# Token weights group by group, routing tables in bf16, and the value product in nine rounds, in a one-core transformer block

## The chip, the core and the metric

The kernel runs on one core of a Trainium2 chip: TensorE (PE) multiplies, VectorE (DVE), ScalarE (ACT) and GpSimd (POOL) work element by element, and SyncE (SP) starts transfers. Each engine runs its own instructions in order; they meet at semaphores. The metric is the device time of one execution in microseconds (us), lower is better.

## What is computed

2 x 1024 tokens of width 256 go through three parts, in fp32:

```python
h = tanh(x @ W1 + b1); energy = h @ W2 + b2
h = (x * softmax(energy, over an axis of length 1)).sum(that axis)   # token weights
h = h + attention(layernorm(h))     # 16 heads, low-rank q and kv, rotary part, causal
h = h + experts(layernorm(h))       # 8 experts, top 2, some experts mapped onto others
```

In the experts, logits give probabilities, the two largest are the choices, and an expert that is nobody's first choice may be replaced by a similar one.

## The kernel before

Everything is written in Bass with a hand-made order: one stream per engine, and semaphores between them. P is 128, a tile is 128 tokens (16 tiles), a group is 4 tiles or 512 tokens (4 groups, `NW`).

**`prepare`** (L79). Per group TensorE makes hidden units (L209), ScalarE the tanh (L265), TensorE the energies (L197, all groups into one bank `ps[2]`). After the last group VectorE subtracts the maximum (L300, L302), ScalarE takes the exponential of all 16 tiles (L267), VectorE divides (L304, L306). Then x is weighted: groups 0 and 1 by VectorE (L316), 2 and 3 by GpSimd (L184), `POOL_WEIGHTS`. The rest follows the list `PREPARE`, which every engine walks: `sums` (mean and variance, L322 to L327), `norm` (Sqrt on ScalarE, L272, normalized tiles on VectorE, L333), `turn` (transposes, L226, copied by ScalarE, L277), `rank` (low-rank kv and q products, L239, L246), `rms`, `stack` (L255 to L356).

**`attention`** (L422). 32 heads, in quads of four (`J`); two heads share a layout in which their rows sit side by side. Head h's scores (L590 to L594, keys by queries) are made beside the maxima of head h+1 (L569 to L573), one pair of chunks per event Y0 to Y11. ScalarE takes the exponential into `prob[:, u]` (L726), GpSimd masks the diagonal block (L759), VectorE reduces the maxima (L803, L806). `ORDERS` says for each head of a quad in what order the events stand, and all engines walk that list: Y and N scores and maxima, M turned maxima, V0 to V3 the value product, O the turned output, A and a the keys of the next pair, B and b its queries, P a projection of the next quad's tile with its rotary part on GpSimd (`arrange`, L481 to L488). Y0 and Y1 of a head stand at the end of the list of the head before, as N0 and N1.

`values(h, v)` (L621) walks the 12 steps u of `ST`, grouped by `VALUES`. Step u is one block of keys against up to four blocks of queries i, each of which goes to column group 32i of the array:

```python
for u in range(*VALUES[v]):
    c, kt, lo = ST[u]
    pe.wait_ge(exp_done, h * NS + u + 1)
    ...
    for i in range(lo // P, 4):
        last = pe.matmul(acc[32 * i:32 * i + 32, c * P:(c + 1) * P], vst[:, n % 2, kt, j, :],
                         prob[:, u, i * P:(i + 1) * P], start=(kt == 0), stop=(kt == 4 * c + i))
```

Near the diagonal a step has 3, 2 or 1 matmuls. A head has 36 matmuls in all, and each is two instructions in the trace, since the data is fp32. `prep` is one bank, used in turn by A, B and P; each waits until ScalarE's copies and VectorE's subtractions of the one before have read it (`prep_free`, L494).

**`experts`** (L893). The attention output is turned and multiplied (L1088) and added (L1306); second layer norm with statistics and normalized tiles on VectorE (L1313 to L1326); ScalarE writes the rows to memory (L1229, L1230) and copies the turned tiles (L1235). Logits: one product with 32 columns for all tokens (L1108), copied (L1280), turned back (L1115), and VectorE goes on at L1474. Routing: `largest` and `presence` find each choice and the count per expert, `ranks` (TensorE, L1125 to L1128) counts who stands ahead, `place` (VectorE, from L1359) gives each token a block and a place in it, `place_rows` writes one-hot rows (L1382), `block_columns` (L1387 to L1392) a table, and `table` (TensorE, L1135) multiplies them into lists of tokens and shares per block. `take_table` turns those into indices (L1402), with which GpSimd gathers rows (L1034). Then 46 blocks run through up (L1161), Silu, down (L1184): 23 of first choices, 23 of second ones, whose table (`table(1)`) is built inside the loop.

Of the kernel before, what the change touches and what calls it, by code (L numbers as in the profile page):

```python
# [17 lines left out]
BF16 = mybir.dt.bfloat16  # L18
# [4 lines left out]
P = 128  # L23
# [41 lines left out]
def three(pe, out, stat, mov, first=True, last=True):  # L65
# [7 lines left out]
POOL_WEIGHTS = 2  # L73
PREPARE = [(stage, int(n)) for stage, n in (event.split(":") for event in """
    sums:0 sums:1 norm:0 sums:2 norm:1 turn:0 sums:3 norm:2 turn:1 norm:3 rank:0 turn:2
    rank:1 rms:0 turn:3 rank:2 rms:1 stack:0 rank:3 rms:2 stack:1 rms:3 stack:2 stack:3""".split())]


def prepare(nc, d, k):  # L79

    with ExitStack() as ctx:
# [52 lines left out]
        with nc.Block() as block:  # L134
# [29 lines left out]
            def _(pool):  # L164
# [14 lines left out]

                for n in range(POOL_WEIGHTS, NW):  # L180
                    tiles = slice(4 * n, 4 * n + 4)
                    pool.wait_ge(x_in[n], 16)
                    pool.wait_ge(wt_ready, 1)
                    pool.tensor_tensor(k["h"][:, tiles, :], xin[:, tiles, :],  # L184
                                       wt[:, tiles].rearrange("p (t a) -> p t a", a=1).to_broadcast([P, 4, D]),
                                       ALU.mult).then_inc(h_weighted, 1)

# [5 lines left out]
            def energies(pe, n):  # L193
                pe.wait_ge(hid_ready, n + 1)
                for i in range(4):
                    t = 4 * n + i
                    last = pe.matmul(ps[2][:, t:t + 1], hid[:, n % 2, i * P:(i + 1) * P], w2[:], start=True, stop=True)  # L197
                last.then_inc(en_ps, 1)

            @block.tensor  # L200
            def _(pe):
# [15 lines left out]
                for stage, n in PREPARE:  # L217
                    if stage == "turn":

                        pe.wait_ge(xn_ready, 4 * n + 4)  # L220
                        for c in range(DC):
# [7 lines left out]
                    elif stage == "rank":  # L229
                        pe.wait_ge(xn_turned, DC * n + 2)  # L230

                        if n == 0:
                            pe.wait_ge(diff_ready, 1)
# [25 lines left out]
            def _(act):  # L259
                act.wait_ge(tok_w_in, 64)  # L260
                for n in range(NW):
# [4 lines left out]
                act.wait_ge(diff_ready, 1)  # L266
                act.activation(ex[:], de[:], ACT.Exp).then_inc(exp_ready, 1)  # L267
                for stage, n in PREPARE:
                    tiles = slice(4 * n, 4 * n + 4)
                    if stage == "norm":  # L270
# [23 lines left out]
            def _(dve):  # L294
                step = Chain(dve, dve_step)
                dve.memset(k["pmax"][:], LOWEST)

                dve.wait_ge(tok_w_in, 64)
                dve.wait_ge(en_ps, NW)
                step.did(dve.tensor_scalar(en[:], ps[2][:, 0:TT], b2[:, 0:1], None, ALU.add))  # L300
                step.settle()
                dve.tensor_tensor(de[:], en[:], en[:], ALU.subtract).then_inc(diff_ready, 1)  # L302
                dve.wait_ge(exp_ready, 1)
                step.did(dve.reciprocal(rs[:], ex[:]))  # L304
                step.settle()
                dve.tensor_tensor(wt[:], ex[:], rs[:], ALU.mult).then_inc(wt_ready, 1)  # L306
                dve.wait_ge(wt_ready, 1)
                dve.wait_ge(const_ready, 1)
                dve.wait_ge(low_w_in, 48)
                for stage, n in PREPARE:  # L310
                    tiles = slice(4 * n, 4 * n + 4)
                    if stage == "sums":
                        if n < POOL_WEIGHTS:
                            dve.wait_ge(x_in[n], 16)
                            for t in range(4 * n, 4 * n + 4):
                                step.did(dve.tensor_scalar(k["h"][:, t, :], xin[:, t, :], wt[:, t:t + 1], None, ALU.mult))  # L316
                            step.settle()
                        else:
                            dve.wait_ge(h_weighted, n - POOL_WEIGHTS + 1)

                        for t in range(4 * n, 4 * n + 4):
                            step.did(dve.bn_stats(stats[:, t, :], k["h"][:, t, :]))  # L322
                        step.settle()
                        for t in range(4 * n, 4 * n + 4):
                            step.did(dve.bn_aggr(mv[:, t, :], stats[:, t, :]))
# [567 lines left out]
def experts(nc, d, k):  # L893
    with ExitStack() as ctx:
# [84 lines left out]
        with nc.Block() as block:  # L979
# [89 lines left out]
            def _(pe):  # L1069
# [122 lines left out]
                for n in range(1, NW):  # L1192
                    turn(n)
# [387 lines left out]
```

## Time and profile before

| | us |
|---|---|
| median of 3 runs | 838.65 |
| lowest, highest | 836.39, 839.08 |
| profiled execution | 838.19 |
| its span, first to last instruction | 836.4 |

The profiled execution is what every row below comes from; its own time is 1.8 us above its span. A busy share is the share of the span in which an engine executed something. A row of the timeline has the start in us from the span's beginning, the busy us, engine, line, operation, output and inputs, and in brackets how long the engine had been idle and what released it. PEld is TensorE loading weights. A granted clock of 1.00 means 2.4 GHz, 0.50 means 1.2 GHz.

### The profile page before, as it was taken

To read this page: it belongs to the slowest core of one execution; us is meant where nothing else is said; L and a number is where in the kernel's file an instruction comes from. 1 tells how busy PE (TensorE), PEld (TensorE's weight loads), DVE (VectorE), ACT (ScalarE), POOL (GpSimd) and SP (SyncE) were. 2 spreads that over 40 slices of the span, in tenths; PEclk is the share of its full clock that TensorE was granted. 3 is DMA by queue.
4 is the path that set the end of the run, shared out by engine and by line. 5 is a ranking of instruction groups with operands and counts; after the bars stand their busy time and mean duration, and the time that the engine had idled before them with its cause. 6 is when DMAs were issued, how large, how long until landed. Compare 5 with 4: busy or idle time off the path is not lost. (4 is left out here: it accounts for less than half of the span.)

```text
span 836.4 us, 19090 instructions
## 1 busy us (share of the span) xinstructions
PE 740.5 (89%) x6704; PEld 563.4 (67%) x6704; DVE 458.4 (55%) x1387; ACT 360.3 (43%) x894; POOL 307.9 (37%) x659
## 2 busy tenths in 40 slices
PE   6296799999999999999999999999985699999990
PEld 3265578778777777777777777777773546666660
DVE  0936464774764765765765765777375542113341
ACT  1224055555554554554555555554432043443320
POOL 0200027327326326426416416512200174316774
PEclk9587589999999999999999999999996689999996
DMA  8100000000000000000000000000095076423331
GB/s 264 23 1 1 0 2 2 1 3 1 3 2 2 2 2 2 2 2 2 2 2 2 2 2 2 2 2 3 3 332 185 13 214 181 132 91 110 109 90 33
DMA packets 27641, 38.20 MB, mean 46 GB/s; under 512 B 7611, under 2 KB 20032, under 8 KB 27552
## 3 DMA queue, kind: packets, MB, share of 16 engines
q0 software_dynamic: 5888, 17.18, 7.3%
q1 hardware_dynamic: 17440, 15.61, 5.9%
q10 hardware_dynamic: 4224, 4.19, 1.4%
q8 instruction: 59, 0.97, 0.5%
q14 instruction: 30, 0.25, 0.1%
HBM read 27.67 MB, written 10.22 MB: 45 GB/s over the span
## 5 line engine op out<-in xcount | busy, mean ns | idle before, releaser
L726 ACT ACTIVATE prob<-sc 128x512 f32<-128x512 f32 (+3 forms) x384 | 176.0, 490 | 138.6 <-PE sc L594 126.3
L759 POOL TENSOR_SCALAR_AFFINE_SELECT prob<-prob 128x128 f32<-128x128 f32 x256 | 71.2, 295 | 267.1 <-ACT prob L726 265.0
L803 DVE CUSTOM_DVE_ANT_0 mxp<-mxp,mask_qk 128x512 f32<-128x512 f32 (+3 forms) x256 | 121.3, 513 | 54.8 <-PE mxp L573 54.4
L569 PE MATMUL mxp<-khi,qhi 48*128 48x512 f32 (+3 forms) x384 | 146.8, 382 | 3.1 <-DVE qlo L791 1.5
L590 PE MATMUL sc<-qhi,khi 50*128 50x512 f32 (+3 forms) x384 | 145.3, 378 | 1.9 <-DVE qhi L834 1.7
L573 PE MATMUL mxp<-khi,qlo 48*128 48x512 f32 (+3 forms) x384 | 134.3, 350 | 0.0
L571 PE MATMUL mxp<-klo,qhi 48*128 48x512 f32 (+3 forms) x384 | 134.1, 349 | 0.0
L592 PE MATMUL sc<-qlo,khi 48*128 48x512 f32 (+3 forms) x384 | 132.9, 346 | 0.0
L594 PE MATMUL sc<-qhi,klo 48*128 48x512 f32 (+3 forms) x384 | 132.3, 345 | 0.0
L806 DVE TENSOR_REDUCE pmax<-mxp 128x1 f32<-128x512 f32 x128 | 85.7, 686 | 39.1 <-PE mxp L573 38.8
L632 PE MATMUL acc<-prob,vst 128*32 128x128 f32 x2304 | 106.6, 277 | 0.0
L590 PEld LDWEIGHTS sc<-qhi,khi 50*128 50x128 f32 x384 | 71.1, 185 | 28.4 <-issue 22.7
L632 PEld LDWEIGHTS acc<-prob,vst 128*32 128x32 f32 x2304 | 77.1, 109 | 18.1 <-issue 12.3
L1161 PE MATMUL pc<-gu,yh 128*128 x184 | 88.4, 603 | 0.4 <-issue 0.4
L1034 POOL DMA_INDIRECT yb<-rows_y,gidx x46 | 44.7, 972 | 97.0 <-DVEq L1410 58.4
L569 PEld LDWEIGHTS mxp<-khi,qhi 48*128 48x128 f32 x384 | 72.6, 189 | 8.9 <-issue 4.6
L573 PEld LDWEIGHTS mxp<-khi,qlo 48*128 48x128 f32 x384 | 73.1, 190 | 5.0
L571 PEld LDWEIGHTS mxp<-klo,qhi 48*128 48x128 f32 x384 | 73.3, 191 | 4.1
L594 PEld LDWEIGHTS sc<-qhi,klo 48*128 48x128 f32 x384 | 72.3, 188 | 3.5
L592 PEld LDWEIGHTS sc<-qlo,khi 48*128 48x128 f32 x384 | 72.3, 188 | 1.5
L1450 DVE TENSOR_TENSOR att<-att,pc 128x256 f32<-128x256 f32 x46 | 19.3, 421 | 80.9 <-PE pc L1171 57.9
L481 POOL TENSOR_TENSOR roc<-raw,cos 128x256 f32<-128x256 f32 x56 | 40.9, 731 | 52.6 <-ACT vst L700 52.6
(229 smaller groups left out, 1318.7 us busy)
## 6 DMA issues: line engine op xcount, KB each, us to landing
gu<-in_guT SPq DMA_DIRECT2D x8, 512.0 KB, 7.4
rows_r<-att SPq DMA_DIRECT2D x23, 128.0 KB, 2.6
xT<-in_xT SPq DMA_DIRECT2D x4, 512.0 KB, 7.6
xin<-in_x SPq DMA_DIRECT2D x4, 512.0 KB, 10.4
dn<-in_dnT SPq DMA_DIRECT2D x8, 256.0 KB, 8.1
rows_y<-att ACTq DMA_DIRECT2D x4, 512.0 KB, 5.8
rows_y<-h ACTq DMA_DIRECT2D x4, 512.0 KB, 6.9
yb<-rows_y,gidx POOLq DMA_INDIRECT x46, 4.0
```

The costliest lines, as they stand in the source:

```text
L569: pe.matmul(out, qhi[own, r, q], khi[own, r, keys], start=True, stop=False)
L571: pe.matmul(out, qhi[own, r, q], klo[own, r, keys], start=False, stop=False)
L573: pe.matmul(out, qlo[own, r, q], khi[own, r, keys], start=False, stop=True).then_inc(max_ps, 1)
L590: pe.matmul(out, khi[more, r, key], qhi[more, r, q], start=True, stop=False)
L592: pe.matmul(out, khi[own, r, key], qlo[own, r, q], start=False, stop=False)
L594: pe.matmul(out, klo[own, r, key], qhi[own, r, q], start=False, stop=True).then_inc(score_ps, 1)
L632: last = pe.matmul(acc[32 * i:32 * i + 32, c * P:(c + 1) * P], vst[:, n % 2, kt, j, :], prob[:, u, i * P:(i + 1) * P], start=(kt == 0), st ...
L726: act.activation(prob[:, u, lo:W], sc[u % BANKS][:, lo:W], ACT.Exp, scale=SCALE).then_inc(exp_done, 1)
L759: pool.affine_select(out=block, in_=block, compare_op=ALU.is_ge, fill=0.0, base=0, pattern=[[1, P]], channel_multiplier=-1).then_inc(causa ...
L803: dve.tensor_tensor_reduce(out=chunk, in0=chunk, in1=mask_qk[:, W - w:W], scale=1.0, scalar=LOWEST, op0=ALU.add, op1=ALU.max, accum_out=ro ...
L806: dve.tensor_reduce(row, chunk, AX.X, ALU.max).then_inc(max_taken, 1)
L1161: last = pe.matmul(ps[i % 2][:], yh[:, i % 3, chunk], gu[:, bass.ds(e, 1), c, :], start=(c == 0), stop=(c == DC - 1))
```

## The change

**Opening.** Scores, exponential and weights are made per group, right behind that group's hidden units, each group with a bank of its own (`ps[2 + n]`). All weighting goes to ScalarE, tile by tile; GpSimd has none. Sums of groups 0 and 1 stand among these steps, and `PREPARE` is reordered:

```diff
-POOL_WEIGHTS = 2
-    sums:0 sums:1 norm:0 sums:2 norm:1 turn:0 sums:3 norm:2 turn:1 norm:3 rank:0 turn:2
-    rank:1 rms:0 turn:3 rank:2 rms:1 stack:0 rank:3 rms:2 stack:1 rms:3 stack:2 stack:3""".split())]
+    norm:0 sums:2 norm:1 weigh:3 sums:3 turn:0 norm:2 norm:3 rank:0 turn:1 rank:1 rms:0 turn:2 stack:0
+    rms:1 rank:2 turn:3 stack:1 rms:2 rank:3 stack:2 rms:3 stack:3""".split())]
...
+                    for t in range(4 * n, 4 * n + 4):
+                        act.activation(k["h"][:, t, :], xin[:, t, :], ACT.Copy, scale=wt[:, t:t + 1]).then_inc(h_weighted, 1)
```

ScalarE in the opening, before; `hid` is the tanh, `ex` the exponential, `sd` the deviation:

```order
L265 ACT_TABLE_LOAD
L265 ACTIVATE hid<-pa,b 128x512 x4
L267 ACTIVATE ex<-de 128x16
L272 ACT_TABLE_LOAD
L272 ACTIVATE sd<-ve 128x4 x2
L277 ACTIVATE xnT<-pa 128x512 x2
```

and of the change, where `h<-xin,wt` is the weighting:

```order
L255 ACTIVATE hid<-pa,b 128x512 x2
L260 ACTIVATE ex<-de 128x4
L267 ACTIVATE h<-xin,wt 128x256 x4
L255 ACTIVATE hid<-pa,b 128x512
L260 ACTIVATE ex<-de 128x4
L267 ACTIVATE h<-xin,wt 128x256 x4
L255 ACTIVATE hid<-pa,b 128x512
L260 ACTIVATE ex<-de 128x4
L267 ACTIVATE h<-xin,wt 128x256 x4
L260 ACTIVATE ex<-de 128x4
L287 ACT_TABLE_LOAD
L287 ACTIVATE sd<-ve 128x4 x2
```

The third and fourth tanh now stand behind the weighting of groups 0 and 1, and the Sqrt table behind three weighted groups.

**Value product.** The steps become nine rounds. In round r each of the four column groups w takes its own next product, `TURNS[w][r]`: first the blocks of query block w of the first half, then those of query block 3 - w of the second half. Round 0 needs step 0, round r step r+3 (`NEEDS`). The reversed half is put right in the division, which becomes two instructions:

```diff
-VALUES = ((0, 4), (4, 6), (6, 9), (9, NS))
+TURNS = [[(0, i, kt) for kt in range(i + 1)] + [(1, 3 - i, kt) for kt in range(8 - i)] for i in range(4)]
+VALUES = ((0, 3), (3, 5), (5, 8), (8, ROUNDS))
...
-    "Y2 M1 O0 A0 a0 Y3 Y4 Y5 B0 V0 b0 Y6 Y7 Y8 M0 P0 V1 A1 a1 Y9 Y10 Y11 B1 V2 b1 P1 V3 N0 N1",
-    "Y2 M1 P2 O0 Y3 Y4 Y5 P3 V0 Y6 Y7 Y8 M0 P4 V1 P5 Y9 Y10 Y11 P6 V2 P7 V3 N0 N1",
...
+    "Y2 M1 O0 A0 a0 Y3 Y4 Y5 B0 b0 Y6 Y7 Y8 M0 P0 V0 V1 A1 a1 Y9 Y10 Y11 P1 V2 V3 B1 b1 N0 N1",
+    "Y2 M1 P2 O0 Y3 Y4 Y5 P3 Y6 Y7 Y8 M0 P4 V0 V1 P5 Y9 Y10 Y11 P6 V2 P7 V3 N0 N1",
...
+                    for r in range(*VALUES[v]):
+                        pe.wait_ge(exp_done, h * NS + NEEDS[r] + 1)
+                        pe.wait_ge(causal, h * ND + sum(u <= NEEDS[r] for u in DIAGONAL))
+                        for w in range(4):
+                            c, i, kt = TURNS[w][r]
```

The third and fourth heads of a quad lose or move the same events (V0 behind M0, and B1 b1 behind V3 in the third). TensorE at the end of the first head of a quad, from Y11's last product to the next head's first, before; `qk` to `prep` is B1, `wkr`, `wqx`, `wkx` are the projection P1, `acc` the value product:

```order
L573 MATMUL mxp<-khi,qlo 128x128
L536 MATMUL prep<-ident,qk 114x128 x4
L632 MATMUL acc<-prob,vst 32x128 x12
L511 MATMUL prep<-wkr,xnT 128x128 x2
L512 MATMUL prep<-wqx,qc 128x192
L513 MATMUL prep<-wkx,kv 128x128
L632 MATMUL acc<-prob,vst 32x128 x6
L590 MATMUL sc<-qhi,khi 128x512
```

and of the change:

```order
L607 MATMUL mxp<-khi,qlo 128x128
L545 MATMUL prep<-wkr,xnT 128x128 x2
L546 MATMUL prep<-wqx,qc 128x192
L547 MATMUL prep<-wkx,kv 128x128
L665 MATMUL acc<-prob,vst 32x128 x16
L570 MATMUL prep<-ident,qk 114x128 x4
L624 MATMUL sc<-qhi,khi 128x512
```

The projection now stands first, V2 and V3 are one piece, and the turned queries come last, right ahead of the next head.

**Experts.** Normalized tiles of the second layer norm move to ScalarE (scale and bias per token). Logits are made per group with the tokens as the stationary side, so they need no copy and no turn. One-hot rows, ranks and tables are bf16, with numbers split so that each piece is exact: the token as row and tile number, the share in three parts with a table of its own:

```diff
-                    pe.matmul(out, before, f[:], start=True, stop=False)
+                    pe.matmul(out, before[:], f[:], start=True, stop=False)
...
+                def share_table(c, out):
+
+                    pe.wait_ge(wtab_ready, c + 1)
+                    for t in range(TT):
+                        last = pe.matmul(out[:, 0:3 * K_BLOCKS], place_hot[c][:, t, :], wtab[:, t].rearrange("p c b -> p (c b)"),
...
+                def share_columns(c):
...
+                    did(dve.tensor_copy(parts[0][:], WT[c][:]))
+                    did(dve.tensor_tensor(rest[:], WT[c][:], parts[0][:], ALU.subtract))
...
+                take_table(0, ps[7])
...
                 expert_map()
-                take_table(0, ps[7])
                 owners(0)
+                share_columns(0)
```

TensorE between the second layer norm and the ranks, before; `att` is turned, `gw` are the logit weights, `lgs` the copied logits:

```order
L1088 MATMUL pc<-wo,attT 128x256 x8
L1099 MATMUL pc<-ident,att 128x128 x24
L1108 MATMUL pc<-attT,gw 32x512 x8
L1115 MATMUL pc<-ident,lgs 128x128 x4
L1125 MATMUL pc<-r_f,mask_qk 128x128
```

and of the change:

```order
L1135 MATMUL pc<-wo,attT 128x256 x8
L1146 MATMUL pc<-ident,att 128x128 x8
L1156 MATMUL pc<-gw,attT 128x8 x8
L1146 MATMUL pc<-ident,att 128x128 x8
L1156 MATMUL pc<-gw,attT 128x8 x8
L1146 MATMUL pc<-ident,att 128x128 x8
L1156 MATMUL pc<-gw,attT 128x8 x16
L1167 MATMUL pc<-f,before 128x128
```

The logits of groups 0 and 1 now stand between the turns, those of 2 and 3 behind the last turn, and the four turns of the copied logits are gone. The two share tables stand in the loop behind up of block 0 and behind down of block 5.

## Rows read from the trace of the kernel before

**Rows 1.** The page, busy us of each engine and share of the span.

```profile
PE 740.5 (89%) x6704; PEld 563.4 (67%) x6704; DVE 458.4 (55%) x1387; ACT 360.3 (43%) x894; POOL 307.9 (37%) x659
```

**Rows 2.** Table by stage: stretch, busy us per engine, granted clock, DMA share, GB/s.

```profile
21.10:35.30 14.20, 0.02 (x1) 0.05 (x1) 13.46 (x36) 1.91 (x4) 6.01 (x4) 0.58 0.19 33
35.30:70.70 35.40, 27.79 (x128) 19.86 (x128) 18.39 (x61) 11.11 (x26) 0.00 (x1) 0.74 0.00 1
...
112.00:603.50 491.50, 476.02 (x5549) 378.76 (x5548) 317.44 (x954) 263.81 (x640) 204.80 (x533) 1.00 0.01 2
...
640.00:672.00 32.00, 18.12 (x104) 17.04 (x104) 17.88 (x64) 1.35 (x4) 4.87 (x5) 0.63 0.10 27
```

**Rows 3.** Timeline of the opening and of the preparation's end.

```profile
13.88 0.95 PE L197 MATMUL pa<-w,hid 128*128 128x1 f32 x8
...
21.92 1.28 ACT L272 ACT_TABLE_LOAD   x1
...
22.44 6.04 DVE L316 TENSOR_SCALAR h<-xin,wt 128x256 f32<-128x256 f32 x4
22.56 3.88 POOL L184 TENSOR_TENSOR h<-xin,wt 128x1024 f32<-128x1024 f32 x2 [20.24 <-DVE wt L306]
...
30.44 1.14 DVE L316 TENSOR_SCALAR h<-xin,wt 128x256 f32<-128x256 f32 x4
...
35.28 1.94 PE L226 MATMUL pa<-ident,xin 128*128 128x128 f32 x8 [14.18 <-DVE xin L333]
...
69.67 0.75 DVE L356 SCALAR_TENSOR_TENSOR kv<-kvhi,lowrow,pa 128x512 fp32r<-128x512 f32 x1 [1.18 <-ACT kvhi L291]
```

**Rows 4.** Timeline of TensorE, first rank step.

```profile
40.38 3.51 PE L239 MATMUL pa<-wkv,xnT 128*128 128x64 f32 x16
43.68 3.73 PE L246 MATMUL pa<-xnT,wq 128*128 128x512 f32 x4
```

**Rows 5.** Timeline of TensorE, first head of a quad, and the second's last group.

```profile
304.85 1.08 PE L632 MATMUL acc<-prob,vst 128*32 128x128 f32 x20
305.87 0.50 PE L590 MATMUL sc<-qhi,khi 50*128 50x512 f32 x1
...
309.74 0.65 PE L632 MATMUL acc<-prob,vst 128*32 128x128 f32 x16
310.57 0.65 PE L530 MATMUL prep<-ident,qk 128*114 128x128 f32 x4 [0.18 <-ACT vst L700]
...
315.09 0.68 PE L511 MATMUL prep<-wkr,xnT 128*128 128x128 f32 x4 [0.99 <-DVE qlo L791]
...
316.25 0.86 PE L632 MATMUL acc<-prob,vst 128*32 128x128 f32 x12
...
335.33 0.86 PE L632 MATMUL acc<-prob,vst 128*32 128x128 f32 x12
```

**Rows 6.** Timeline: queries' copy, masks in a second head, a score behind VectorE.

```profile
313.34 0.60 ACT L711 ACTIVATE qhi<-prep 114x512 fp32r<-114x512 f32 x1 [0.43 <-PE prep L536]
...
334.55 0.79 POOL L759 TENSOR_SCALAR_AFFINE_SELECT prob<-prob 128x128 f32<-128x128 f32 x3
...
353.81 0.50 PE L590 MATMUL sc<-qhi,khi 50*128 50x512 f32 x1 [0.21 <-DVE qhi L834]
```

**Rows 7.** Timeline of the routing.

```profile
633.89 1.08 ACT L1235 ACTIVATE attT<-pc 128x512 f32<-128x512 f32 x2 [1.52 <-PE pc L1099]
...
640.08 0.29 DVE L1475 TENSOR_REDUCE s_mx<-r_p 128x16 f32<-128x128 f32 x1
...
644.65 5.04 PE L1127 MATMUL pc<-r_f,mask_qk 128*128 128x120 f32 x30
...
650.01 0.17 DVE L1359 COPY v_tot<-pc 128x8 f32<-128x8 f32 x1 [2.90 <-PE pc L1128]
...
657.58 7.10 PE L1135 MATMUL pc<-tab,attT 128*128 128x69 f32 x32 [3.88 <-DVEq L1393]
...
690.61 3.70 PE L1135 MATMUL pc<-tab,attT 128*128 128x92 f32 x32
```

More of the change, by code:

```diff
@@ L178, in _ @@
                 pool.sem_inc(const_ready, 1)
[L180 to L186, printed above, removed]
                 step.did(pool.memset(k["vst"][:], 0.0))
@@ L195, in energies @@
                 for i in range(4):
-                    t = 4 * n + i
-                    last = pe.matmul(ps[2][:, t:t + 1], hid[:, n % 2, i * P:(i + 1) * P], w2[:], start=True, stop=True)
+                    last = pe.matmul(ps[2 + n][:, i:i + 1], hid[:, n % 2, i * P:(i + 1) * P], w2[:], start=True, stop=True)
                 last.then_inc(en_ps, 1)
@@ L259, in _, with hidden @@
             def _(act):
-                act.wait_ge(tok_w_in, 64)
-                for n in range(NW):
+                def hidden(n):
                     act.wait_ge(hid_ps, n + 1)
@@ L312, in _ @@
                     if stage == "sums":
[L313 to L325, printed above, removed]
-                        step.settle()
-                        dve.tensor_scalar(ve[:, tiles], mv[:, tiles, 1], 1e-5, None, ALU.add).then_inc(var_ready, 1)
+                        sums(n)
                     elif stage == "norm":
@@ L937, in experts @@
         sidx = sb("sidx", [P, K_BLOCKS], mybir.dt.uint32)
-        ones, before, places = (k["mask_qk"][:, i * P:(i + 1) * P] for i in range(3))
+        places_f, before_f, ones_f = (k["mask_qk"][:, i * P:(i + 1) * P] for i in range(3))
         iot = sb("iot", [P, E])
@@ L1008, in _ @@
                 step.did(pool.memset(M["lt"][:], 1.0))
-                step.did(pool.memset(ones, 1.0))
-                step.did(pool.memset(before, 1.0))
+                step.did(pool.memset(ones_f, 1.0))
+                step.did(pool.memset(before_f, 1.0))
                 step.settle()
@@ L1191, in _ @@
                 residual(3)
-                for n in range(1, NW):
-                    turn(n)
-                logits()
-                turn_logits()
+                turn(1)
+                logits(0)
+                turn(2)
+                logits(1)
+                turn(3)
+                logits(2)
+                logits(3)
                 ranks(0)
@@ L1223, in deviation, with normalized @@
                     act.activation(sd[:, 4 * n:4 * n + 4], ve[:, 4 * n:4 * n + 4], ACT.Sqrt).then_inc(sd_ready, 1)
+                def normalized(n):
+                    act.wait_ge(norm_ready, n + 1)
+                    if n == 0:
+                        act.wait_ge(at_turned, NW * DC)
+                    for t in range(4 * n, 4 * n + 4):
+                        act.activation(xn[:, t, :], h[:, t, :], ACT.Identity, scale=rstd[:, t:t + 1],
+                                       bias=nmr[:, t:t + 1]).then_inc(xn_ready, 1)
                 def take_tokens(n):
```

272 lines of the change are left out of this document (178 added, 94 removed), and 4 rows, old and new, of the table ORDERS.

## The prediction

> **What bounds the kernel now.** I read the page's busy shares first, then a table by stage, then each changed stage in order of time. The page says TensorE 89% of the span, VectorE 55%, ScalarE 43% [rows 1]. By stage the picture splits in three [rows 2]. In attention (112 to 603.5 us) TensorE is busy 476.0 of 491.5 us at a granted clock of 1.00, with VectorE at 317 and ScalarE at 264: whatever TensorE does less there comes off the span, unless a wait takes its place. In the preparation (35.3 to 70.7) it is busy 27.8 of 35.4 at 0.74, and in the routing (640 to 672) 18.1 of 32.0 at 0.63: these two are chains of short steps through several engines. The sum is made against the profiled execution, 838.19 us with a span of 836.4, 1.8 us outside; the median of the runs is 838.65, so half a microsecond more.
>
> **A. Opening.** Before, the energies are there at 21.1; weights for all tokens follow, then VectorE multiplies four tiles in 6.04 us while GpSimd does its own 3.88 of multiplying and then a memset. The same four instructions take 1.14 once GpSimd is done. The first turn stands at 35.28 and the last kv piece ends at 70.4 [rows 3]. After, group 0's energies are there at 14.8 (13.88 and 0.95, [rows 3]). Their small steps are known in size (about 0.2 each, with hand-offs 1.5 together), so ScalarE starts weighting at about 16.4. No row shows it scaling from SBUF. Its copy of 512 columns takes 1.08 for two [rows 7], so 0.54 bounds a tile of 256 from above; VectorE's 1.14 for four bounds it from below at 0.29. I take 0.40, 1.6 a group. Its in-order queue is then: weigh 0, tanh 2, exp 1, weigh 1, tanh 3, exp 2, weigh 2, exp 3, done at 25.3. The Sqrt table load (1.28, [rows 3]), which used to hide behind the multiplies, is now on the path: first deviation at 26.8, normalized group at 28.5, first turn at 28.6 instead of 35.28. TensorE goes straight into the first rank step (40.38 before, after two turns, 7.2 us at the low clock, [rows 4]): it ends at 38.5 instead of 47.2. From there 23.2 us were left; the new order has one more turn in it and puts each stack behind its rms round trip, so I take 25. The stage ends near 63.5: **-7**, between -3 (one more rank step at the low clock, +3.4) and -9.
> The Trainium skill (ScalarE: Activation LUTs, Rules for kernel authors) says to use VectorE, not ScalarE, for multiplications. The same page puts the table load at about 1283 ns, where the row has 1.28.
>
> **B. Value product.** One head runs 36 matmuls, each in two passes, into four column groups that work side by side. The rows name the rate: 20 instructions in four steps 1.08, 16 in two steps 0.65, 12 in three steps 0.86 [rows 5]. Time does not follow instructions (12 cost more than 16), it follows steps: 0.22 plus 0.1075 for each of two passes per step. Twelve steps are 24 passes, nine rounds 18: 6 x 0.1075 = 0.645 a head, x 32 = **-20.6**.
> Fewer groups: from the start of a group to the next operation are 1.02 (304.85 to 305.87, [rows 5]) for 8 passes worth 0.86: each insertion costs 0.15 more. Four heads had 14 insertions and have 9: 40 fewer, **-6.0**.
> The Trainium skill (TensorEngine Tiling (Array Packing), Key Properties) says that changing the tiling mode drains the engine. By that rule the saving goes with the number of insertions, and the 0.15 here agrees.
> Idle that goes: in the first head of a quad project 1 waited 0.99 for the low queries, and turning keys 0.18 for the projection's copies [rows 5]; a second 0.18 is in the next head. Project 1 now stands ahead of that turn, and five rounds cover the copies. 1.35 x 7 quads = **-9.4**.
> Waits that come: round r now needs step r+3, where a step needed only itself. (a) In the second head GpSimd finishes two rotary tiles before it masks steps 9 to 11: these masks run 334.55 to 335.34, and TensorE came to V3 at 335.33 [rows 5, 6], just in time. V2 now needs the masks of 9 and 10 and stands one projection (1.2) earlier; moving V0 away pulls GpSimd forward by only 1.02. I get 0.95 of waiting, x 7 = **+6.6**. (b) In heads 3 and 4 the last rounds stand right behind Y11 with its exponential and mask still to come: 0.1 and 0.25, x 8 = **+2.8**. (c) The turn of the next pair's queries moves behind V3, so ScalarE's copy (0.60, [rows 6]) and the subtraction behind it stand on VectorE's path ahead of the first maxima of the next head. TensorE already waits 0.21 for VectorE's maxima row two steps later [rows 6]. Following that queue I get 0.34 in one head and 0.1 in another, x 7 = **+3.1**. VectorE's division in two parts (+0.1 a head) lies beside TensorE's work; were that cover gone it would cost 3.
> Sum of B: **-23.5**, kept at **-23** because the last pair has less of it. Ends: -13 if each quad waits 1.3 more, -32 if (a) to (c) cost almost nothing.
>
> **C. Routing.** (1) Normalizing moves from VectorE to ScalarE, 16 tiles at 0.29 to 0.54 (0.45 with two operands, estimated between them), where ScalarE also issues the row writes and copies the turns. Its last copy ended at 634.97 [rows 7]; in order I get 636.5, **+1.5**. But the logits no longer wait for a pass of 32 columns, a copy and four turns, 634.97 to 640.08: eight small matmuls of the last group, 16 instructions at 0.12 (an energy, [rows 3]) to 0.22 (a rank, [rows 4]), about 2.8 with the hand-off: **-2.2**. (2) Ranks: 5.04 for 30 instructions [rows 7], 5.9 in all; VectorE stood waiting until 650.01. In bf16 each matmul is one pass: at the same price per instruction half, 2.9; VectorE itself arrives about 0.5 before that: **-2.9** (0 if bf16 costs what fp32 did, -3.4 at most). (3) Table 0: 7.10 for 32 instructions [rows 7]. Sixteen at the same price are 3.5, and I take 2.6, since a narrower weight may load faster: **-4.5** (0 to -6). (4) Two more small steps before the indices leave, **+0.4**; the one-hot writes of 128x1024 in bf16, 0 to -1.2, taken **-0.3**; the expert map and owners now follow the first indices, about 6 us, and the first gather takes 7, so only **+0.2**. (5) In the expert loop a share table is added, once at the low clock (+2.0) and once warm (+1.2), and table 1 falls from 3.70 to 1.3: **+0.8**. Sum **-7**, between -2 and -12.
>
> **Total**: 838.2 - 7 - 23 - 7 = **801 us**.
>
> **Rivals.** *Masks do not bite.* If the exponentials and masks keep ahead because everything else of the head moved forward, (a) to (c) shrink from 12.5 to about 4: 793. For it: GpSimd is busy only 205 of 491 us [rows 2]. Against: in that head its work is packed right before the masks [rows 6]. *ScalarE becomes the late engine* in the opening and the routing: at 0.54 a tile three groups in series add 2, sixteen normalized tiles 3, and a rank step at the low clock 3.4: 809. This is where the skill's rule on multiplications would bite. For it: it has the longest queue there. Against: it was idle for most of 21 to 35 us. *The value product gets no shorter*, because a pass is set by instructions after all or four different blocks load their weights slower: then 20.6 is not saved and 822 is left. Against: 16 instructions in two steps already ran at full width. *Slower*: the four column groups no longer run side by side once each takes another block, keys and half of the bank. With two of four at a time a pass costs 0.215: 18 x 0.215 - 2.58 = +1.29 a head, +41 in place of -20.6, 863. It decides from 0.17 us a pass, where B's loss eats A, C and the rest of B. Against: before, they already took four different blocks of prob.
>
> **Chances.** Forecast (797 to 806) 0.48; masks do not bite 0.22; ScalarE late 0.17; values no shorter 0.08; slower 0.03; no difference 0.02. About 0.3% (2.5 us) is what a measurement of this kernel can tell from no change. Faster 0.95, same 0.02, slower 0.03. The range takes in the forecast, the second rival with B's deeper end and the third: 789 to 815.
>
> **What would show it.** Right: first turn near 28.6 and attention beginning near 64; the value groups at 1.30 busy for 20 matmuls and 1.08 for 16; insertions nine to a quad; rank instructions halved, table 0 under 3.5. Wrong: a second head whose V2 waits more than 2 us on GpSimd's mask; a first turn after 31; the pass at more than 0.13; the last copies of the routing's turns more than 3 us after the last normalized tile. The forecast fails most easily in B's waits, since they hang on differences of a few tenths between four queues.

## The result and the profile after

The changed kernel takes 799.74 us (median of four runs, 798.01 to 801.42) against 838.15 before (now four runs, 836.39 to 839.08): a ratio of 0.954, 95% interval 0.951 to 0.958. The profiled execution took 801.07 us with a span of 799.3, so 37.1 us of span went. Medians and ranges are of all runs of a kernel; a ratio and its interval leave out runs more than 1.5% above the kernel's fastest, which only clock_held (800.97 and 804.5) and best_of_parts (792.3 and 792.4) below have. First the page's line of busy times, to be set beside [rows 1]: TensorE does 28 us less and is as full as before.

```profile
PE 712.8 (89%) x6714; PEld 541.9 (68%) x6714; DVE 452.3 (57%) x1442; ACT 374.2 (47%) x928; POOL 304.5 (38%) x657
```

The table by stage of the changed kernel (stretch and its length; busy us of TensorE, its weight loads, VectorE, ScalarE and GpSimd with instructions; granted clock; DMA share; GB/s) answers to [rows 2]. The preparation (27.2 to 61.5, before 35.3 to 70.7) stands 8 to 9 us earlier but is hardly shorter, 34.3 against 35.4, and as full as it was, 26.4 us of TensorE against 27.8: what went is the stretch ahead of it. The routing (613 to 636) lies wholly at the low level of the clock, 0.50, which is 1.2 GHz.

```profile
27.20:61.50 34.30, 26.44 (x128) 18.81 (x129) 18.18 (x61) 10.89 (x26) 0.03 (x1) 0.80 0.00 1
61.50:103.00 41.50, 33.38 (x148) 28.20 (x148) 23.43 (x76) 11.08 (x33) 2.85 (x5) 0.62 0.00 1
103.00:576.00 473.00, 456.97 (x5549) 362.66 (x5548) 314.20 (x985) 263.96 (x640) 204.39 (x533) 0.99 0.01 2
...
613.00:636.00 23.00, 5.03 (x56) 3.81 (x56) 19.22 (x72) 1.23 (x4) 4.97 (x5) 0.50 0.14 37
```

**Opening.** Timelines of the changed kernel, of ScalarE and of TensorE, against [rows 3, 4]: start, duration, engine and line, what it does, and in brackets the idle time ahead of it with what ended it.

```profile
15.61 1.71 ACT L267 ACTIVATE h<-xin,wt 128x256 f32<-128x256 f32 x4 [0.50 <-DVE wt L327]
...
23.80 1.28 ACT L287 ACT_TABLE_LOAD   x1
...
27.27 1.94 PE L218 MATMUL pa<-ident,xin 128*128 128x128 f32 x8 [5.41 <-DVE xin L363]
...
33.37 3.49 PE L236 MATMUL pa<-xnT,wq 128*128 128x512 f32 x4
...
61.51 1.19 PE L545 MATMUL prep<-wkr,xnT 128*128 128x128 f32 x4 [1.73 <-PEq L133]
```

ScalarE weights four tiles in 1.71, the first turn stands at 27.27 instead of 35.28, and attention's first product at 61.51 instead of 70.74 (of these 9.2 us, 0.65 is an earlier first transfer).

**Value product.** Timeline of TensorE at the value product of three heads of a quad, and the matmul line of the value product on the page (total us, mean ns, idle ahead of it), of the changed kernel and then of the kernel before, against [rows 5]:

```profile
299.40 1.08 PE L665 MATMUL acc<-prob,vst 128*32 128x128 f32 x32
...
303.23 0.62 PE L652 MATMUL mxp<-ident,qk 128*114 128x128 f32 x4 [0.39 <-DVE pmax L836]
...
311.96 1.30 PE L665 MATMUL acc<-prob,vst 128*32 128x128 f32 x40
...
318.19 0.68 PE L665 MATMUL acc<-prob,vst 128*32 128x128 f32 x16 [0.82 <-POOL prob L792]
...
332.06 1.40 PE L665 MATMUL acc<-prob,vst 128*32 128x128 f32 x32
```
```profile
L665 PE MATMUL acc<-prob,vst 128*32 128x128 f32 x2304 | 84.9, 278 | 6.2 <-POOL prob L792 5.8
```
```profile
L632 PE MATMUL acc<-prob,vst 128*32 128x128 f32 x2304 | 106.6, 277 | 0.0
```

Five rounds take 1.30, four take 1.08; the line went from 106.6 to 84.9, so 21.7 us of busy time went. The 1.40 at 332.06 is the same piece as the 1.08 at 299.40. I take its 0.32 more as waiting for exponentials and masks inside the piece, which no bracket shows; orders_tuned below bears this out for the fourth head. TensorE's waits in the changed kernel, then in the kernel before (total us, times, longest):

```profile
PE acc L665 <- POOL prob L792: 5.8, 7, 0.8
PE mxp L652 <- DVE pmax L836: 5.8, 15, 0.4
```
```profile
PE prep L511 <- DVE qlo L791: 7.0, 7, 1.0
PE prep L511 <- ACT vst L700: 1.3, 7, 0.2
PE prep L530 <- ACT vst L700: 1.3, 7, 0.2
```

Before, project 1 waited 7.0 for the low queries, a projection of the second head 1.3 for the copies, and the turn of keys 1.3 for the copies; these three, 9.6, are gone, and the two above came.

**Routing.** Timeline of the changed kernel, TensorE and VectorE, against [rows 7]:

```profile
606.34 6.83 PE L1156 MATMUL pc<-gw,attT 128*128 128x8 f32 x32
...
613.21 0.29 DVE L1576 TENSOR_REDUCE s_mx<-pc 128x16 f32<-128x128 f32 x1 [10.93 <-PE pc L1156]
...
617.48 1.02 PE L1169 MATMUL pc<-f,ones 128*128 128x120 bf16 x15
...
623.02 2.48 DVE L1460 TENSOR_TENSOR attT<-places,in 128x1024 bf16<-128x1024 bf16 x2
...
627.00 1.12 PE L1177 MATMUL pc<-tab,attT 128*128 128x69 bf16 x16 [6.05 <-DVEq L1472]
```

The sixteen table matmuls are 16 instructions in 1.12 where they were 32 in 7.10, the fifteen rank matmuls 15 in 1.02 where they were 30 in 5.04. But the last logits are 32 instructions (an fp32 matmul counts as two) of 0.21 each, 6.83 in a row behind the last turn.

The ledger of spans, by four points that each trace has: attention's first product, the first copy of an output in attention (what I call the ramp, attention's start, ends there, with head 0), the experts' first turn, and the end. All kernels but the first two are the experiments below; read a column down.

| kernel | opening | ramp | attention | rest | span |
|---|---|---|---|---|---|
| before | 70.7 | 56.1 | 478.2 | 231.3 | 836.4 |
| changed | 61.5 | 57.4 | 458.7 | 221.7 | 799.3 |
| opening_alone | 61.8 | 58.6 | 478.3 | 233.7 | 832.3 |
| attention_alone | 70.1 | 53.3 | 462.4 | 234.2 | 820.1 |
| routing_alone | 70.1 | 56.0 | 478.2 | 223.2 | 827.5 |
| rounds_only | 60.4 | 57.5 | 476.0 | 221.1 | 815.0 |
| orders_only | 61.4 | 58.0 | 467.3 | 223.1 | 809.8 |
| masks_earlier | 60.8 | 53.3 | 453.2 | 222.5 | 789.8 |
| low_queries_earlier | 61.4 | 57.2 | 458.7 | 221.7 | 799.1 |
| logits_in_one_pass | 59.9 | 55.2 | 458.8 | 220.2 | 794.2 |
| clock_held | 59.7 | 44.6 | 462.4 | 223.8 | 790.5 |
| weighting_on_vector | 63.0 | 58.3 | 458.9 | 223.1 | 803.3 |
| orders_tuned | 60.9 | 57.1 | 455.9 | 222.2 | 796.1 |
| best_of_parts | 61.4 | 55.4 | 453.2 | 220.7 | 790.7 |

### The profile page after: what moved, and what is told of

It is laid out like the page before. It is cut to its first block and busy times, and to the rows that moved or that the text cites. A ratio compares the mean times of both kernels' runs of the same rounds, so it can differ in the third digit from the quotient of the medians.

```text
span 799.3 us, 19238 instructions
## 1 busy us (share of the span) xinstructions
PE 712.8 (89%) x6714; PEld 541.9 (68%) x6714; DVE 452.3 (57%) x1442; ACT 374.2 (47%) x928; POOL 304.5 (38%) x657
## 5 line engine op out<-in xcount | busy, mean ns | idle before, releaser
L839 DVE TENSOR_REDUCE pmax<-mxp 128x1 f32<-128x512 f32 x128 | 84.0, 684 | 13.4 <-PE mxp L607 13.2
L665 PE MATMUL acc<-prob,vst 128*32 128x128 f32 x2304 | 84.9, 278 | 6.2 <-POOL prob L792 5.8
L665 PEld LDWEIGHTS acc<-prob,vst 128*32 128x32 f32 x2304 | 56.6, 109 | 24.5 <-issue 11.0
```

The costliest lines, as they stand in the source:

```text
L665: last = pe.matmul(acc[32 * w:32 * w + 32, c * P:(c + 1) * P], vst[:, n % 2, kt, j, :], prob[:, c * 4 + kt, i * P:(i + 1) * P], start=(kt ...
L839: dve.tensor_reduce(row, chunk, AX.X, ALU.max).then_inc(max_taken, 1)
```

## Experiments

### The three parts, each alone

The kernel before, with one of the three parts of the diff applied and nothing else:

```diff
-    sums:0 sums:1 norm:0 sums:2 norm:1 turn:0 sums:3 norm:2 turn:1 norm:3 rank:0 turn:2
+    norm:0 sums:2 norm:1 weigh:3 sums:3 turn:0 norm:2 norm:3 rank:0 turn:1 rank:1 rms:0 turn:2 stack:0
```

> The kernel before with the opening of the change alone (weights, weighting and sums group by group, weighting on ScalarE). If the three parts add up, the attention's first product stands near 61.5 us as in the changed kernel and the time falls by 8 to 9 us of 838.2, to about 829.5. Rival: part of the 9.2 us read there is not the opening's own but depends on what follows (a shift that attention gives back), then 832 or more. Prediction's term A: -7.

Measured: 833.26 (831.09 to 834.44) against 838.59, ratio 0.993, interval 0.990 to 0.997: -5.3, not -9, though clear of the scatter. The opening has its whole gain in the trace (61.8), but the ramp behind it is 2.5 longer and the rest 2.4. The granted clock says why. Windows of TensorE (stretch, length, busy us, clock), first of the kernel before, then of opening_alone, then of the changed kernel:

```profile
75.00:85.00 10.00, 6.51 (x51) 0.99 0.01 2
...
104.00:108.00 4.00, 4.00 (x18) 0.50 0.00 0
108.00:112.00 4.00, 4.00 (x24) 0.50 0.00 2
112.00:120.00 8.00, 8.00 (x89) 0.99 0.01 2
```
```profile
75.00:85.00 10.00, 5.74 (x20) 0.64 0.00 0
...
108.00:112.00 4.00, 4.00 (x44) 0.94 0.02 4
```
```profile
75.00:85.00 10.00, 5.74 (x20) 0.62 0.00 0
...
108.00:112.00 4.00, 4.00 (x21) 0.55 0.00 0
```

The stretch at 1.2 GHz begins some 7 us earlier with the earlier attention (near 85 before, near 77.5 in both others, by the clocks of 75 to 85), but ends at 108 in the one and near 111.6 in the other, against 112 before: more of the first head's work falls into it. In the rest, opening_alone had its fp32 ranks at 0.50 throughout, where the kernel before had part of them faster (5.04, [rows 7]; timeline of opening_alone):

```profile
646.16 6.41 PE L1157 MATMUL pc<-r_f,mask_qk 128*128 128x120 f32 x30
```

> The kernel before with the attention's part alone (nine rounds, merged groups, new orders, division in two parts). If the parts add up: -18.3, about 820. Prediction's term B: -23. If something of the opening or the routing had hidden a loss of attention, 822 or more. In the second head of a quad 0.8 us of waiting for GpSimd's masks, and 0.4 for VectorE's maxima in heads one and three.

Measured: 820.6 (819.17 to 821.84), ratio 0.978, interval 0.975 to 0.981: -18.0, as expected. The attention column fell by 15.8 only, since its last heads (576 on) ran at the low clock: their last output took 14.1 instead of 10.9, while the steady quads (four heads, from output to output) take 60.55, as in the changed kernel. The ramp fell by 2.8; the waits are those of the changed kernel, 5.8 for the masks and 5.8 for the maxima.

> The kernel before with the routing's part alone (bf16 pieces, logits by group, normalizing on ScalarE, shares later). If the parts add up: -9.6, about 828.5. Prediction's term C: -7. A rival gives 831 or more: that a part of the 9.6 comes from the kernel's other edits.

Measured: 827.85 (826.24 to 829.26), ratio 0.986, interval 0.983 to 0.990: -10.7 by the medians, and 8.1 in the rest column of the trace. Beside attention_alone and opening_alone, whose old routing took 234, the new one at 221.7 is worth 12. That bf16 matters more the more of the routing lies at 1.2 GHz is my reading of these four columns; no run changes the clock alone. The three medians sum to -34, against -38.4 measured together; 3 to 4 us of that is the low stretch at the end of attention_alone, which the changed kernel's profile does not have.

### Rounds without orders, orders without rounds

First the changed kernel with the old orders (two of the four lines shown), then the changed kernel with the old steps:

```diff
+    "Y2 M1 O0 A0 a0 Y3 Y4 Y5 B0 V0 b0 Y6 Y7 Y8 M0 P0 V1 A1 a1 Y9 Y10 Y11 B1 V2 b1 P1 V3 N0 N1",
+    "Y2 M1 P2 O0 Y3 Y4 Y5 P3 V0 Y6 Y7 Y8 M0 P4 V1 P5 Y9 Y10 Y11 P6 V2 P7 V3 N0 N1",
```
```diff
+VALUES = ((0, 4), (4, 6), (6, 9), (9, NS))
...
+                    for u in range(*VALUES[v]):
+                        c, kt, lo = ST[u]
```

> The changed kernel with the four orders of the kernel before: only the nine rounds are left of the attention's edit, the insertions (14 to four heads) and the places of the turns are the old ones. By the sum behind the prediction, passes alone give -20.6, and the merging and moving gives -6.0 - 9.4 + 12.5 = -2.9, so this kernel would be about 3 slower than the changed one, 803. Rival, that the waits cost less than the insertions and turns bring: 5 or more slower, 805 to 810. Rival, that the old orders were as good and the gain is of the passes alone: 800 or less. The busy time of the value product's line tells the price of a pass apart from the insertions.

Measured: 816.01 (815.13 to 817.17), ratio 0.973, interval 0.970 to 0.976. That is 16 slower than the changed kernel where I had 3; even the rival's 805 to 810 was too low. Timeline of its second head (the last row is the fourth head's V0) and its line on the page:

```profile
313.97 1.09 PE L665 MATMUL acc<-prob,vst 128*32 128x128 f32 x24
...
325.06 0.68 PE L665 MATMUL acc<-prob,vst 128*32 128x128 f32 x16 [1.23 <-POOL prob L792]
...
345.85 1.18 PE L665 MATMUL acc<-prob,vst 128*32 128x128 f32 x24
```
```profile
L665 PE MATMUL acc<-prob,vst 128*32 128x128 f32 x2304 | 94.7, 280 | 10.1 <-POOL prob L792 8.6
```

Three rounds are worth 0.86 (another head's V0 took just that); here the piece takes 1.09 and 1.18, which I put down to its place: V0 stands right behind Y5 (with one projection between in the second head), and its round 2 needs step 5. The busy time fell by 11.9 instead of 20.6, and 8.6 of waiting for masks ate most of the rest. Fewer passes are worth 2.2 us in the old places.

> The changed kernel with the twelve steps and the division of the kernel before: of attention's edit only the four orders are left (nine insertions to four heads, other places of the turns). With rounds_only this makes a square of four. Rounds alone shortened the attention stage by 0.8 us (534.35 to 533.51), rounds and orders together by 18.3. If the two add, the orders alone give 17.4 and this kernel has an attention stage of about 517, 801 in all. Rival: the two only pay together (rounds need later places, later places need rounds). By the rows, orders alone then give the 40 insertions (6.0) and the idle that left (9.4), less the waits for maxima (5.8), so about 10, an attention stage of 524 to 525, 808 in all; the value line's busy time would be 102 to 107, and the waits for GpSimd's masks near zero, since a step needs only its own mask.

Measured: 811.52 (808.1 to 811.85), ratio 0.966, interval 0.963 to 0.969. The page's line and the wait:

```profile
L663 PE MATMUL acc<-prob,vst 128*32 128x128 f32 x2304 | 99.7, 278 | 0.0
```
```profile
PE mxp L649 <- DVE pmax L834: 5.8, 15, 0.4
```

The attention column gives the square: from 478.2, rounds alone -2.2, orders alone -10.9, both -19.5. That would leave 6.4 us that come only together, but in orders_only the clock was low for 3.4 us near the end of the column (579 to 583). That is up to 1.7 of it by my estimate, half of the stretch, so the orders alone give -10.9 to -12.6, and 4.7 to 6.4 come only together. The steady quads, which no low stretch touches, favour the lower end: 63.4 before, 63.1 with the rounds, 61.5 with the orders, 60.5 with both, so 0.6 a quad, some 4 in seven, only together. The rival, that the two pay only together, is right in that, though the orders alone give somewhat more than its 10. The busy time fell by 6.9 with the same passes: 40 insertions fewer, 0.17 each, where I had 0.15. The Trainium skill (TensorEngine Tiling (Array Packing), Key Properties) says that a change of tiling mode drains the engine; by that rule the busy time falls with the insertions, and the 0.17 agrees; no run here shows a drain itself. The wait for the maxima is here as well, without any rounds: it belongs to the place of B1 and b1, and goes when these go back (low_queries_earlier, below).

### One wait at a time

First masks_earlier, then low_queries_earlier:

```diff
-    "Y2 M1 P2 O0 Y3 Y4 Y5 P3 Y6 Y7 Y8 M0 P4 V0 V1 P5 Y9 Y10 Y11 P6 V2 P7 V3 N0 N1",
+    "Y2 M1 P2 O0 Y3 Y4 Y5 P3 Y6 Y7 P4 Y8 M0 P5 V0 V1 Y9 Y10 Y11 P6 V2 P7 V3 N0 N1",
```
```diff
-    "Y2 M1 O0 A0 a0 Y3 Y4 Y5 B0 b0 Y6 Y7 Y8 M0 P0 V0 V1 A1 a1 Y9 Y10 Y11 P1 V2 V3 B1 b1 N0 N1",
+    "Y2 M1 O0 A0 a0 Y3 Y4 Y5 B0 b0 Y6 Y7 Y8 M0 P0 V0 V1 A1 a1 Y9 Y10 Y11 B1 V2 b1 V3 P1 N0 N1",
...
-    "Y2 M1 O0 A0 a0 Y3 Y4 Y5 B0 b0 Y6 Y7 Y8 M0 V0 V1 A1 a1 Y9 Y10 Y11 V2 V3 B1 b1 N0 N1",
+    "Y2 M1 O0 A0 a0 Y3 Y4 Y5 B0 b0 Y6 Y7 Y8 M0 V0 V1 A1 a1 Y9 Y10 Y11 B1 V2 b1 V3 N0 N1",
```

> The changed kernel with one line changed: in the second head the projections 4 and 5 stand one and three places earlier, so that GpSimd's rotary tile 5 is done before the masks of steps 9 to 11 are due. If these masks are what TensorE waits for (0.82 x 7 = 5.7), that wait goes and the time falls by 4 to 6, to about 795. Rival: what the wait hides is late as well (ScalarE's copies of the projections now stand ahead of the exponentials of steps 8 and 9), then 0 to 2 less and a new wait on ScalarE in its place.

Measured: 798.33 (791.58 to 801.64), ratio 0.952, interval 0.950 to 0.955. The wait is gone (page, below), nothing came in its place, and the attention column is 5.5 shorter. The medians of whole runs do not show it: the intervals overlap, and its runs lie 10 us apart, with mean granted clocks between 0.919 and 0.934. Runs at like clocks do: 795.9 and 796.6 at 0.926, where the changed kernel took 801.4 at 0.928 and low_queries_earlier, which is as fast as it, 802.2 at 0.926. The profiled run, the fastest, had its clock back at 102, the changed kernel's at 111.6; its shorter ramp is that, not the masks.

```profile
L665 PE MATMUL acc<-prob,vst 128*32 128x128 f32 x2304 | 83.7, 278 | 0.4
```

> The changed kernel with two lines changed: in the first and third head the turn of the next pair's second half of queries and VectorE's subtraction stand ahead of the last rounds again. If VectorE's backlog behind this subtraction makes TensorE wait 0.39 ahead of the turn of the maxima in the head after (15 times, 5.8 in all), seven or eight of these fall away, -3 (one head of a pair of each quad) to -5.8; rounds 5 to 8 come 0.6 later, so their own waiting inside the group (1.40 instead of 1.08 in the third head) goes too, up to -2.4. Rival: the projection that now follows the turn waits for the subtraction, 0.3 to 0.7 x 7, and eats it: no change.

Measured: 801.29 (799.97 to 803.14), ratio 0.955, interval 0.953 to 0.958: no change. The wait for the maxima left the list, the steady quad stayed at 60.6, and the projection behind the turn waits as much, as the rival had it (TensorE's waits in this kernel):

```profile
PE prep L545 <- DVE qlo L824: 5.4, 7, 0.8
```

> The changed kernel with the logits of the kernel before (a pass of 32 columns, a copy, four turns). Between the last copy of the turns and the softmax's first reduce stood 5.11 before and 6.03 now, where the prediction had 2.9. If the 32 small matmuls behind the last turn at the low clock (0.213 each) are what is long, this kernel is 0.5 to 1.5 faster than the changed one. Rival, the old form is as slow at this clock (its 8 passes of 512 columns double at the low clock, from 2.4 to 4 or more): 2 to 4 slower.

The edit puts the logits of the kernel before into the changed one:

```diff
-                        for c in range(DC):
-                            last = pe.matmul(ps[2][:, t * E:(t + 1) * E], yT[:, c, t * P:(t + 1) * P], gw[:, c, :],
+                    for c in range(DC):
+                        for n in range(NW):
+                            last = pe.matmul(ps[6][32 * n:32 * n + 32, :], gw[:, c, :], yT[:, c, n * W:(n + 1) * W],
```

Measured: 800.53 (795.95 to 801.44), ratio 0.954, interval 0.951 to 0.956. From the experts' first turn to the softmax's first reduce 34.5 instead of 35.6; the pass takes 3.64 at the low clock (timeline of TensorE), and the rest column is 1.5 shorter. A small gain that only the rows show.

```profile
603.11 3.64 PE L1157 MATMUL pc<-attT,gw 128*32 128x512 f32 x16 [1.03 <-ACT attT L1309]
```

> The changed kernel with three of the edits tried or priced here together: projections 4 and 5 earlier in the second head (masks_earlier), the logits in one pass (logits_in_one_pass), and in the fourth head the next head's first score step ahead of the last rounds, so that their exponentials and masks are done when TensorE comes (1.40 instead of 1.08 inside that group). If the steady quad was 59.75 with the first alone and the third gives 0.3 a quad, it is 59.4 here against 60.5; the stage behind attention loses 1.1 to 1.5. In all 8 to 10 less than the changed kernel at the same granted clocks, 790 to 793. Rival: the fourth head's maxima come late in its place, and the quad stays at 59.7 or more, 794 to 796.

Beside the orders of masks_earlier and the logits in one pass, the fourth head got `Y9 Y10 Y11 N0 V2 V3 N1`. Measured: 797.36 (789.4 to 799.05), ratio 0.949, interval 0.945 to 0.953. The fourth head's last piece takes 1.08 now, the third head's, unchanged, still 1.40: so the 0.32 in it was waiting for what N0 now leaves time for. Yet the steady quad is 59.7, as with the masks alone: the fourth head's output comes 0.8 later and the next head's is as much sooner. The rival was right on the quad; the median is 1.4 above its 794 to 796, and in the profiled execution attention's last stretch, from 565 on, ran at the low clock.

### Weighting on VectorE

```diff
-                        act.activation(k["h"][:, t, :], xin[:, t, :], ACT.Copy, scale=wt[:, t:t + 1]).then_inc(h_weighted, 1)
+                        step.did(dve.tensor_scalar(k["h"][:, t, :], xin[:, t, :], wt[:, t:t + 1], None, ALU.mult))
```

> The changed kernel with the weighting on VectorE, group by group, and nothing on ScalarE or GpSimd. By the Trainium skill (ScalarE: Activation LUTs, Rules for kernel authors) multiplications belong on VectorE. Theory A: VectorE's 6.04 for four tiles in the kernel before was long because GpSimd worked beside it; here the four take about 1.14 as the lone ones did, against 1.70 on ScalarE, and the first deviation, 25.09 in the changed kernel, stands 0 to 3 earlier. Rival: VectorE's queue is then the longer one (1.14 more a group beside its statistics of 1.4 to 1.9 each), and the first product of attention stands 0 to 2 later. In time of the kernel: within 3 us of the changed one by either.

Measured: 804.98 (804.58 to 807.35), ratio 0.961, interval 0.958 to 0.965, so 5 slower than the changed kernel where I had at most 3. Timeline of its VectorE and of TensorE's first turn:

```profile
18.15 1.14 DVE L323 TENSOR_SCALAR h<-xin,wt 128x256 f32<-128x256 f32 x4
```
```profile
29.61 1.94 PE L218 MATMUL pa<-ident,xin 128*128 128x128 f32 x8 [9.01 <-DVE xin L355]
```

Four tiles take 1.14 once GpSimd has no work beside them, as theory A had it (6.04 in [rows 3]). Yet the first turn is 2.3 later than with ScalarE, and attention's first product 1.5. Only these 1.5 of the 5 are the opening's own: the ramp is 0.9 longer and the rest 1.4, with mean clocks of 0.921 to 0.927 against the changed kernel's 0.928 to 0.931. The Trainium skill (ScalarE: Activation LUTs, Rules for kernel authors) gives multiplications to VectorE. As a rate it holds here, 1.14 against 1.71; as a choice for this chain the two openings decide for ScalarE by 1.5; that the reason is VectorE's longer queue is the rival's argument, which no further run tries.

### Keeping the clock

The gaps that this run fills, in the changed kernel's timeline of TensorE:

```profile
73.47 0.62 PE L564 MATMUL prep<-ident,qk 128*114 128x128 f32 x4 [0.96 <-DVE qk L522]
...
76.65 0.62 PE L570 MATMUL prep<-ident,qk 128*114 128x128 f32 x4 [2.56 <-DVE klo L817]
...
78.78 0.76 PE L603 MATMUL mxp<-khi,qhi 48*128 48x512 f32 x1 [1.50 <-DVE qlo L824]
```
```diff
+                def hold(times):
+                    for _ in range(times):
+                        pe.matmul(acc[:, 0:W], ident[:], xn[:, 0, 0:W], start=True, stop=True)
...
                 for t in range(BT):
                     project(0, t)
+                hold(1)
...
                     turn_keys(0, hh)
+                    hold(3 if hh == 0 else 1)
...
                     turn_queries(0, hh)
+                    hold(1)
```

> The changed kernel with seven matmuls added that compute nothing that is used (identity times 512 columns into the free accumulator bank, 0.86 us each at the high clock), placed where TensorE waits between the last projection of the first head pair and its first maxima (idle of 0.96, 2.56, 1.50, 1.46 and 1.46 us at 72.5 to 88). In the changed kernel TensorE's granted clock falls to 0.50 at 76.9, right behind this idle time, and stays there to 111.6 with TensorE busy for most of it. Theory: the idle time is what the clock falls on; with it filled the stretch from 77 to 112 runs at 1.00, and as some 28 us of it are TensorE's own work at half speed, the kernel gains 8 to 14, about 788. Rival: the clock falls there anyway, for another reason than these gaps, then the fillers cost 0 to 3 and the kernel is the same or slower.

Measured: 792.59 (787.7 to 804.5), ratio 0.944, interval 0.940 to 0.948, below the changed kernel's 0.951 to 0.958. Four of its six runs (787.7 to 793.0) lie below every run of the changed kernel; the other two, 800.97 and 804.5, stand outside the ratio. Windows of TensorE in its profiled execution, 792.24:

```profile
75.00:85.00 10.00, 7.59 (x34) 1.00 0.00 0
85.00:95.00 10.00, 9.74 (x73) 1.00 0.01 2
95.00:104.00 9.00, 8.92 (x132) 1.00 0.01 2
```

The clock stays at 2.4 GHz, and the ramp takes 44.6 instead of 57.4. So filling the gaps kept the clock in this execution, and work added to TensorE made the kernel faster. It does not hold every time: the runs' mean clocks reach from 0.951 (787.7) down to 0.924 (804.5), and in the profile of best_of_parts, with the same fillers, the clock fell at 81 all the same. Part of the gain was lost again here: the clock fell at the end of attention, 556 to 570, which cost 3.7 in that column.

> The changed kernel with the three edits that gained where their own rows were read: projections 4 and 5 earlier in the second head, the logits in one pass, and the seven unused matmuls that keep TensorE busy through the gaps ahead of the first maxima. From the stages: first product of attention to first copy of an output 44.6 (clock_held) instead of 57.4; steady quad 59.75 (masks_earlier) instead of 60.5; first turn of the routing to the first reduce of the softmax 34.5 (logits_in_one_pass) instead of 35.6. If the three add up the time is 12.8 + 5.4 + 1.1 to 1.5 = about 19 less than 801, so 781 to 784 where the clock is held, and about 10 more in an execution in which it falls all the same. Rival: the clock falls at the end of attention or earlier in the routing in exchange for the stretch that was held, so that 3 to 6 are lost there: 786 to 790.

Measured: 788.68 (779.87 to 792.4), ratio 0.934, interval 0.929 to 0.939. This beats the kernel before by 51 us in its own series (839.58) and the changed one by 11. Its times follow the mean clock, from 779.9 at 0.952 to 792.4 at 0.935; the profiled execution is the 792.4, and in it the clock was low from 81 to 88 and from 91 to 112 after all. Its attention column, 453.2, has the whole gain of the masks. The forecast had two cases, and both came: 781 to 784 with the clock held (two runs of 779.9), about 10 more where it falls (three of 791.4 to 792.4). The fall at the end of attention that its rival had is not in this profile. That the fillers act shows best against orders_tuned, the nearest kernel without them: its six runs have mean clocks of 0.923 to 0.933, and these 0.935 to 0.952.

## Why the prediction came out as it did

The time was forecast at 801 and came at 799.7, but several terms missed and made up for each other.

**A, -7.** By the ledger the opening gained 9.2, the ramp lost 1.3. The steps were nearly all in time: ScalarE's weighting began at 15.6 (I had 16.4) at 0.43 a tile (0.40), the first turn stood at 27.3 (28.6), the first rank step ended at 36.9 (38.5), the stage at 61.5 (63.5). What failed is the step from the stage to the kernel: I took a stage's gain as the kernel's. Alone it gives 5.3, because 2.5 go back in the ramp at the low clock and the old routing met a lower clock too. In the changed kernel the ramp is 4.1 longer than with the value product alone (57.4 against 53.3).

**B, -23.** The price of a pass and of a group held: 1.30 for five rounds, 1.08 for four, an insertion 0.17. The statement that 20.6 would be saved by passes did not hold on its own: in the old places the passes gave 2.2, and both halves together 19.5. The prediction priced passes and places each by itself, as if they added. By the rows of the changed kernel: busy time -21.7 where passes and insertions made -26.6; idle that goes -9.6 (forecast -9.4); (a) +5.8 (+6.6); (b) lies inside the busy time, 0.32 in each third and fourth head, about 5 (+2.8); (c) +5.8, 0.39 in fifteen heads (+3.1). These make -19.7, and the attention column fell by 19.5; so close a match is partly luck, as the sum is over 32 heads and the column over 31, and the first head, in the ramp, gained 2.8 in attention_alone. With those 2.8 the whole of B is about -22, near the -23. So (a) was right, (b) and (c) were sized at about half: I followed the queue for one head and took the wait as rarer than it is.

**C, -7.** The rest column fell by 9.6, and its terms missed in both directions. (1), forecast +1.5 and -2.2, failed twice: normalizing on ScalarE cost nothing (from the experts' first turn to the last copy 29.9 before and 29.6 now), and the logits cost 0.9 more (5.11 to 6.03), since 32 instructions, not 16, stand behind the last turn, at the upper price; the order shown with the change has both last groups there. (2), -2.9, and the writes, -0.3: from the first reduce to the table 17.5 before and 13.8 now, -3.7. The one-hot writes have no part in it, 1.24 each in bf16 as in fp32. (3), -4.5: the sixteen bf16 table matmuls took 1.12, not 2.6, -6.0. (4), the steps ahead of the first gather: +0.5, as forecast. (5), +0.8: from the first gather to the end -1.0, with a first share table of 1.14 at the low clock where I had 2.0.

**Rivals.** That the masks would not bite is refuted by the 5.8 of waiting, and masks_earlier prices them: 5.5. That ScalarE would be late is refuted: its steps were in time in the opening and the routing, and with VectorE in its place the opening was 1.5 longer. That values get no shorter, or the column groups fall apart, is refuted by the 1.30.

What stays open: why the clock comes back at 102 in one execution and at 111.6 in another of nearly the same program, why the fillers keep it in some executions only, and whether the low stretch at the end of attention, which four of the fourteen profiles have, has gaps of its own as its cause. None of these was tried.

## What to carry to other kernels

Work cut from a full engine pays only if what it needs is ready at its place: here the cut alone gave 2 us, the reordering alone 11 to 12.6 and both 19.5, so price the needs of the new piece together with its place. A stage's gain is not the kernel's until the granted clock behind it has been read: look for a stretch at 0.50 with a busy TensorE and for the gap ahead of it, and try filling the gap, over several runs. Judge effects of a few us by the stage's rows, or by runs at like mean clocks, where run-to-run changes of the clock are larger than the effect.

## What the runs showed of the hardware

- The end of a low stretch differs by up to 9.5 us between profiles of nearly the same program (102.1 in masks_earlier's, 111.6 in the changed kernel's), and times of one kernel spread by 10 us with the mean clock (791.58 at 0.934 to 801.64 at 0.920). The Trainium skill (TensorE: Matmul & The Clock Gate, Part 1) says that the gate follows how busy the array was and that its moment varies from run to run. Both are seen here, the first in clock_held's 1.00 with the gaps filled.
- The fifteen bf16 rank matmuls, of 8 to 120 columns, take 0.068 each on average at 1.2 GHz (1.02 in all), the same in fp32 two instructions of 0.21 each (6.41 for thirty): a sixth, where I had a half.
- VectorE's four multiplications: 6.04 with GpSimd at work beside them, 1.14 without.
- An instruction of an fp32 matmul with 8 columns costs as much as the mean of those with 8 to 120, 0.21 at the low clock (6.83 for 32, 6.41 for 30).
